# Sparse attention: one score per tile on TensorE, scores copied ahead of the drop, own key excluded first

**Profiler page.** The page is one execution under the profiler, slowest core; times in us unless marked ns, Lnnn a source line. Parts: engine busy times, 40 slices in busy tenths (PEclk is TensorE's granted clock), DMA queues, the critical chain, the costliest instruction groups (busy, mean ns, idle before and its releaser), DMA issues.

```text
span 2455.5 us, 46321 instructions
## 1 busy us (share of the span) xinstructions
PE 1961.0 (80%) x11286; PEld 1226.7 (50%) x11286; DVE 2286.7 (93%) x8657; ACT 1778.6 (72%) x3593; POOL 1940.0 (79%) x3140
## 2 busy tenths in 40 slices
PE   3775857788888888888888888888888888888877
PEld 1232335555555555555555555555555555555555
DVE  5664879999999999999999999999999999999996
ACT  2343657777787878777777777777877787778775
POOL 5731657888888888888888788888888888888885
PEclk9887979999999999999999999999999999999999
DMA  1000100000000000000000000000000000000000
GB/s 36 15 6 22 31 5 3 3 12 3 13 2 13 2 13 2 13 2 11 2 13 2 2 13 2 13 2 13 2 13 2 13 2 13 0 13 2 12 3 14
DMA packets 30736, 22.07 MB, mean 9 GB/s; under 512 B 14229, under 2 KB 27291, under 8 KB 30683
## 3 DMA queue, kind: packets, MB, share of 16 engines
q1 hardware_dynamic: 26996, 18.72, 2.9%
q0 software_dynamic: 2048, 2.10, 0.4%
q10 hardware_dynamic: 1639, 0.65, 0.1%
HBM read 15.03 MB, written 2.10 MB: 7 GB/s over the span
## 4 chain that ended last, share of the span: by engine, by line
DVE 56%; PE 12%; issue 7%; POOL 6%; ACT 4%; DVEq 1%; POOLq 0%; SPq 0%; DMA 0%; ACTq 0%
DVE c_largest L1716 15%; DVE c_left L1714 14%; DVE c_left_lesser L1706 6%; DVE c_greater L1704 5%; DVE c_greater L1677 5%; DVE c_greater L1708 5%; DVE c_largest L1718 5%; PE c_ps_o L1138 4%; PE c_ps_s L1119 3%; PE c_ps_t L1126 2%; ACT c_scores L1359 1%; POOL c_lesser L1539 1%; ACT c_expT L1374 1%; PE c_ps_f L1168 1%; POOL c_masked L1638 1%
## 5 line engine op out<-in xcount | busy, mean ns | idle before, releaser
L1138 PE MATMUL c_ps_o<-c_expT,room 128*33 128x128 f32 x5120 | 656.6, 275 | 338.7 <-ACT c_expT L1374 336.6
L1138 PEld LDWEIGHTS c_ps_o<-c_expT,room 128*33 128x33 f32 x5120 | 519.1, 111 | 583.0 <-ACT c_expT L1374 559.3
L1638 POOL TENSOR_TENSOR c_masked<-c_scores,c_masked 128x516 f32<-128x516 f32 x512 | 655.6, 1280 | 27.5 <-ACT c_masked L1364 22.9
L1364 ACT ACTIVATE c_masked<-c_scores,c_shift 128x516 f32<-128x516 f32 x512 | 371.8, 726 | 284.3 <-POOL c_shift L1631 282.8
L1119 PE MATMUL c_ps_s<-c_kT,room 128*128 128x512 f32 x1024 | 547.5, 617 | 1.4 <-ACT c_scores L1359 1.4
L1714 DVE MATCH_REPLACE8 c_left<-c_largest,c_left 128x274 f32<-128x274 f32 x1024 | 435.5, 425 | 0.0
L1716 DVE MAX8 c_largest<-c_left 128x8 f32<-128x274 f32 x1024 | 434.7, 425 | 0.0
L1539 POOL TENSOR_TENSOR c_lesser<-c_both,c_greater 128x258 int32<-128x258 int32 x512 | 375.3, 733 | 59.7 <-DVE c_greater L1677 0.4
L1369 ACT ACTIVATE c_masked<-c_masked,c_shift 128x516 f32<-128x516 f32 x512 | 370.5, 724 | 46.2 <-POOL c_masked L1638 45.3
L1374 ACT ACTIVATE c_expT<-c_ps_t 128x640 f32<-128x640 f32 x512 | 357.1, 698 | 26.6 <-PE c_ps_t L1128 25.9
L1359 ACT ACTIVATE c_scores<-c_ps_s 128x512 f32<-128x512 f32 x512 | 301.1, 588 | 100.3 <-PE c_ps_s L1119 96.3
(11 more groups left out here) (238 smaller groups left out, 2685.2 us busy)
## 6 DMA issues: line engine op xcount, KB each, us to landing
c_w_routed<-in_w_routed SPq DMA_DIRECT2D x64, 129.0 KB, 2.0
c_x_in<-normedT SPq DMA_DIRECT2D x32, 130.0 KB
e_w<-in_w_experts SPq DMA_DIRECT2D x32, 97.0 KB, 1.9
room<-mem_v SPq DMA_DIRECT2D x128, 0.5 KB
out<-c_result SPq DMA_DIRECT2D x15, 128.0 KB, 2.0
hidden<-in_table,token_ids POOLq DMA_INDIRECT x64, 2.5
beta<-in_betas ACTq DMA_DIRECT2D x1, 256.0 KB
gamma<-in_gammas SPq DMA_DIRECT2D x1, 256.0 KB
```

The lines of the kernel that those rows point to most:

```text
L1138: last = nc.tensor.matmul(ps_o[0:HV, j * P:(j + 1) * P], vals[u][:, c, :], expT[j % 2][:, c, :], start=(c == 0), stop=(c == T))
L1364: nc.scalar.activation(masked[j % 2][:, :], scores[u][:, j, :], ACT.Relu, scale=-STEEP, bias=shift[:, j, 1:2]).then_inc(dropped, 1)
L1638: nc.gpsimd.tensor_tensor(masked[j % 2][:, :], scores[u][:, j, :], masked[j % 2][:, :], ALU.subtract) \
```

**Starting point.**

| what | value |
|---|---|
| median of 3 runs | 2459.93 us (2459.33 to 2460.76) |
| the profiled execution | 2457.3 us, its span 2455.5 us |
| VectorE busy | 2286.7 us (93%) |
| TensorE busy | 1961.0 us (80%) |
| GpSimd busy | 1940.0 us (79%) |
| ScalarE busy | 1778.6 us (72%) |
| mean granted TensorE clock | 0.97 |
| VectorE busy between 1000 and 1600 us | 593.76 of 600 us |
| ScalarE's copy of one tile of scores | 588 ns, 512 times |
| setup's last ScalarE copy | starts at 21.08 us |
| the next phase's first VectorE operation | starts at 22.25 us |

**Task.**

```python
k = jnp.concatenate([k, mem_k], axis=2)               # 512 keys and 4 memory keys per head
v = jnp.concatenate([v, mem_v], axis=2)
scores = jnp.einsum('bhnd,bhsd->bhns', q, k) * hd ** (-0.5) * scale
scores = jnp.where(diag, neg, scores)                 # the own key is excluded
vk = jax.lax.top_k(scores, 32)[0][..., -1:]
scores = jnp.where(scores < vk, neg, scores)          # all but the 32 largest are dropped
out = jnp.einsum('bhns,bhsd->bhnd', jax.nn.softmax(scores, axis=-1), v)
```

**Patch.** Three things move. The fills of the lower half of `normedT` go from VectorE in `setup` to GpSimd at the start of `experts`, and TensorE waits for them ahead of the first expert products. On TensorE each turn issues one score: in turns 0 to 2 the next tile of the next head, in turn 3 the first tile of the head after that; before, two scores of the next head were issued around the last product of the head before, and none in turn 3. The value projections are split over turns 2 and 3. ScalarE copies the scores ahead of the drop, GpSimd excludes the own key right after the shift, and four scalings on GpSimd are at other turns.

```diff
 # setup, VectorE
-            nc.vector.memset(t["normedT"][D:P, :], 0.0).then_inc(scaled, 1)
-            dve.wait_ge(scaled, 1)
-            nc.vector.memset(t["normedT"][D:D + 1, :], 1.0).then_inc(ones_set, 1)
-            dve.wait_ge(ones_set, 1)
             dve.wait_ge(loaded, 16 * len(loads))
 # experts, TensorE
             pe.wait_ge(ready, 1)
+            pe.wait_ge(below_set, 2)
 # experts, GpSimd
+            nc.gpsimd.memset(t["normedT"][D:P, :], 0.0).then_inc(below_set, 1)
+            pool.wait_ge(below_set, 1)
+            nc.gpsimd.memset(t["normedT"][D:D + 1, :], 1.0).then_inc(below_set, 1)
+            pool.wait_ge(below_set, 2)
             pool.sem_inc(h_saved, 1)
 # attention1_ffn, TensorE
-            def project_values(b, hh, first=False):
+            def project_values(b, hh, tiles=range(T), first=False):
...
-                for j in range(T):
+                for j in tiles:
...
-                last.then_inc(values_ps, 1)
+                if T - 1 in tiles:
+                    last.then_inc(values_ps, 1)
...
             def head(b, hh, first=False, last=False):
...
-                ahead = not (last and hh >= H - 2)
+                two_more = not (last and hh >= H - 2)
                 last = last and hh == H - 1
-                if not last:
-                    score(b, hh + 1, 0)
-                if not first:
-                    apply(n - 1, 1 - u, T - 1)
-                if not last:
-                    score(b, hh + 1, 1)
-                turn_over(n, 0)
-                side(b, hh * T, first_batch, last_batch)
-                for j in range(1, T):
-                    if not last and j + 1 < T:
+                for j in range(T):
+
+                    if j + 1 < T and not last:
                         score(b, hh + 1, j + 1)
+                    elif j + 1 == T and two_more:
+                        score(b, hh + 2, 0)
                     if j == 1:
...
-                    if ahead and u == 0 and j + 1 == T:
+                    if j == 3 and u == 0 and two_more:
+                        project_values(b + (hh + 2) // H, (hh + 2) % H, (2, 3))
+                    if j:
+                        apply(n, u, j - 1, turns)
+                    elif not first:
+                        apply(n - 1, 1 - u, T - 1)
+                    turn_over(n, j)
+                    if j == 2 and u == 0 and two_more:
                         pe.wait_ge(v_copied, n + 2)
-                        project_values(b + (hh + 2) // H, (hh + 2) % H)
-                    apply(n, u, j - 1, turns)
-                    turn_over(n, j)
+                        project_values(b + (hh + 2) // H, (hh + 2) % H, (0, 1))
                     side(b, hh * T + j, first_batch, last_batch)
...
             for j in range(T):
                 score(0, 0, j)
+            score(0, 1, 0)
 # attention1_ffn, ScalarE
                 for j in range(T):
-                    drop(n, u, j)
                     if not last:
                         copy_scores(b, hh + 1, j)
+                    drop(n, u, j)
 # attention1_ffn, GpSimd
-                if at in (19, 21, 22, 23):
-                    scale_head(b, 0, (19, 21, 22, 23).index(at))
+                if at in (19, 23, 25, 27):
+                    scale_head(b, 0, (19, 23, 25, 27).index(at))
...
                     nc.gpsimd.tensor_tensor(shift[:, j, :], largest[:, j, 0:TOPK:TOPK - 1], factors[:, :], ALU.mult) \
                         .then_inc(shifts, 1)
+                    if not last:
+                        exclude_self(b, hh + 1, j)
                     if j == 0:
                         take_greater(n, T - 1)
...
                     if not last:
-                        exclude_self(b, hh + 1, j)
                         add_halves(n + 1, 1 - u, j)
```

More of the change, by code:

```diff
@@ L135, in setup @@
         ids_loaded, gathered = sem("ids_loaded"), sem("gathered")
-        mixed, scaled, copied, ones_set = sem("mixed"), sem("scaled"), sem("copied"), sem("ones_set")
+        mixed, scaled, copied = sem("mixed"), sem("scaled"), sem("copied")
         block = ctx.enter_context(nc.Block())
@@ L192, in _ @@
             nc.tensor.matmul(ps_mix[:, :], wq[:, :], wk[:, :], start=True, stop=True).then_inc(mixed, 1)
-            pe.wait_ge(scaled, 5)
+            pe.wait_ge(scaled, 4)
             for head in range(H):
@@ L220, in _ @@
             nc.vector.tensor_scalar(mem_scale[:, :], mem_scale[:, :], HD ** -0.5, None, ALU.mult).then_inc(scaled, 1)
-            dve.wait_ge(scaled, 3)
+            dve.wait_ge(scaled, 2)
             wq_part = t["w_q"][:, :].rearrange("p (h c) -> p h c", h=H)
@@ L229, in _ @@
                                         ALU.add).then_inc(scaled, 1)
-            dve.wait_ge(scaled, 7)
+            dve.wait_ge(scaled, 6)
 def attention0(nc, a, t):
@@ L639, in experts @@
         x3_ready, x3T_ps, x3T_saved = sem("x3_ready"), sem("x3T_ps"), sem("x3T_saved")
-        vals_cleared = sem("vals_cleared")
+        vals_cleared, below_set = sem("vals_cleared"), sem("below_set")
         chain = sem("chain")
```

**Effect.** Run time went up by 2.5%.

The changed kernel takes 2523.68 us (2521.15 to 2524.36) against 2460.35 us before: 1.0254 times as long, with an interval of 1.0236 to 1.0272. It is slower by about 63 us. The profiled execution has a span of 2522.6 us, 67.1 us more than before.

What follows compares the result with a forecast made beforehand. The prediction took VectorE to bound the sparse attention at about 4.0 us a tile. It summed 2459.9 - 17 (waits) - 5.5 (setup) + 3.3 (later expert products) to about 2441 us, 2433 to 2452 in 8 of 10 cases.

Steps and rivals of the forecast that it cites:

- The sparse attention is set by VectorE: Sparse attention, from about 330 us to the end: VectorE sets the pace, about 4.0 us a tile, and idles little.
- TensorE's earlier first score takes away VectorE's waits for the exclusion, 17 us: Sparse attention: the head's first score, issued a whole turn earlier, removes VectorE's waits for GpSimd's exclusion, 17 us.
- so I take off these waits: Sparse attention: with the earlier score, ScalarE's copy and GpSimd's exclusion ahead of drop and integer halves, 17 us are saved.
- The rival: Sparse attention: copy ahead of drop delays subtraction and lesser halves, 47 us lost, 2488 us; slower by over 0.2%: chance 0.06.
- ScalarE's idle time just hides the copy: Sparse attention, within the rival: ScalarE's idle time of 0.54 us a drop just hides its copy of 588 ns.
- The setup becomes 5.5 us shorter: Setup: without the fills on VectorE, about 5.5 of 6.9 us are won; GpSimd's last gather limits the rest.
- The fills on GpSimd delay the first expert products by 3.3 us: Start of the experts: fills on GpSimd last from 210.90 to about 226 us, so first products begin 3.3 us later.
- the forecast's terms: For the moved fills: setup 5.5 us shorter, TensorE's first expert products 3.3 us later.

**Why the prediction was wrong.**

The main cause: GpSimd's early exclusion of the own key closes a ring between ScalarE and GpSimd: subtraction, exponent, side work and copy of the next scores, exclusion, lesser halves (the lesser of each pair of scores), and the next subtraction. It takes 4.2 us a turn, where VectorE needs 4.02 to 4.03. With the exclusion alone put back behind the subtraction the changed kernel took 2446.0 us instead of 2523.7. By the medians, one part added after another, the moved fills cost 4 us, TensorE's new order (one score a turn) with the moved scalings gained 24, the copy ahead of the drop cost 6, and the early exclusion on top of these cost 78. That makes the 63 us; the forecast had put the last term at nothing.

Step by step:

- The sparse attention is set by VectorE, one tile in about 4.0 us. That was so before, and is so again when the ring is cut. In the changed kernel it isn't: with VectorE's pair maximum, the larger of each pair of scores, replaced by an operation of one input, which GpSimd did not hold up, the turn stayed at 4.20 us and the kernel at 2520.4 us.
- TensorE's earlier first score takes away VectorE's waits for the exclusion, 17 us. This held. With both the copy and the exclusion back in their old order, but TensorE's new order kept, the waits were gone and the kernel took 2440.2 us, against 2464.6 us with the fills moved and nothing else. That is 24 us, more than forecast: the waits, 15.7 us of 2,000 with the fills alone, were gone, and the pair maximum, which the forecast left as it was, became shorter, 415 ns instead of 430. The moved scalings are in this difference too.
- ScalarE's copy and GpSimd's exclusion go ahead, "so I take off these waits". This is the step that failed: it put the price of the early exclusion at nothing, and it was 78 us. It looked at who waits for the exclusion, VectorE, and not at what the exclusion itself waits for. The copy stands behind the exponent and the side work of the turn before on ScalarE, the exponent behind GpSimd's subtraction, and that now behind the exclusion. Before, the exclusion came after the subtraction, when the copy was mostly done; GpSimd was idle ahead of it for 44 us of 2,000. Afterwards it was 320 us. With the copy moved one turn earlier, into ScalarE's wait for the subtraction, and the exclusion left first, the idle time was 0.2 us and the kernel took 2436.4 us.
- The rival, by which the copy ahead of the drop makes the drop late, 47 us. It named the right result, a slower kernel, but not the cause. Its reading that ScalarE's idle time just hides the copy was already off: 0.54 us a drop is less than the copy's 0.588 us. With the copy first and the exclusion back behind the subtraction the kernel took 2446.0 us (2443.6 to 2448.0), with both back 2440.2 (2439.8 to 2442.0), so the copy's place cost about 6 us; the subtraction waited 31.7 us of 2,000 for the drop, against 13.0. With the exclusion first and the copy behind the drop it took 2990.8 us: given the early exclusion, the copy's new place keeps the loss small.
- The setup becomes 5.5 us shorter. It was 5.6 us.
- The fills on GpSimd delay the first expert products by 3.3 us. This step failed too, by its path. They lasted 13.8 us, where 15 were estimated, but the delay, counted from the phase's first GpSimd operation, was 13.4 us. The fills did not hold up the products by their end; they held up two scalings of VectorE in the router's chain, one stretched from 0.17 to 6.87 us and one from 0.22 to 5.76, and a third then met GpSimd's first addition, 1.01 us instead of 0.16. The forecast had put the effect of the fills on VectorE at nothing. The fills moved alone made the kernel about 4 us slower (3 to 9 by the interval), where the forecast's terms come to 2.2 us faster.

By the section "Who interferes with whom" of the page "SBUF — State Buffer" of the Trainium skill, a VectorE instruction with two SBUF inputs contends with a GpSimd instruction that reads SBUF; the port pair that they share is an exclusive lock, and the order of issue decides who blocks. The traces agree: the pair maximum took 0.40 us alone and 1.19 us when it met a subtraction in flight. Counting such meetings alone would have put the cause on VectorE; the one-input pair maximum shows that they were how the ring's pace reached VectorE, and not what set it.

What stays open: what the moved scalings on GpSimd do by themselves. They stayed in every kernel in which the exclusion or the copy was put elsewhere.

**What to carry to other kernels.**

Before a step is moved forward in an in-order queue, follow its own inputs backwards until they come to an operation behind it in the same queue; if they do, the move has closed a ring, and its links have to be added up, side work included, and held against the bottleneck's turn. An engine that is busy without waits, as VectorE was for 1999.13 of 2,000 us, need not be the one that sets the pace: compare the mean duration of one and the same operation between two profiles before believing its busy share. Work moved to an idle GpSimd wasn't free where VectorE ran a serial chain beside it: two scalings there took 12.2 us longer.

**What the runs showed of the hardware.**

- A pair maximum, with its two inputs, that started while GpSimd subtracted ended about 0.28 us after GpSimd's operation (1010.57 against 1010.29 us; 0.28 to 0.32 us in all 117 such meetings of the changed kernel), and the time it stood still is recorded as busy. Against GpSimd's sum of the halves it was the same, save for 28 pair maxima that started within 0.03 us of the sum and took 0.40 us. With the exclusion first and the copy behind the drop, where the meetings were the rule, the pair maximum took 955 ns in the mean.
- It goes the other way as well: GpSimd's sum of the halves took 0.64 us alone and 0.82 us when it started at 1010.25 us, within the pair maximum.
- A maximum over neighbours with one input of 258 elements a lane took 0.41 us and was never stretched in 476 turns: the longest took 0.42 us.
- A fill on GpSimd of 8,192 columns took 6.92 us, as on VectorE (6.88), on 64 lanes and on one alike. Beside it a VectorE scaling of 16 columns took 6.87 us, while a reciprocal that started during the second fill took its usual 0.15 us. By the same section of the page "SBUF — State Buffer" of the Trainium skill, `tensor_scalar` can enter a mode that uses both port pairs; the two scalings, 6.87 and 5.76 us, agree with that.
